# One transposing matmul instead of four for the row maxima of a quad of heads

**Profiler page.** How to read it: one execution, slowest core, us unless ns; L and a number is a source line. 1 busy time by engine, 2 the same in 40 slices (tenths; PEclk the granted TensorE clock), 3 DMA queues, 4 the chain that set the end, 5 groups by cost and what they waited for, 6 DMA issues and landing times. The chain is left out here.

```text
span 1004.5 us, 20601 instructions
## 1 busy us (share of the span) xinstructions
PE 844.3 (84%) x5765; PEld 369.9 (37%) x5765; DVE 738.1 (73%) x1630; ACT 608.1 (61%) x1161; POOL 320.4 (32%) x623
## 2 busy tenths in 40 slices
PE   2079999888888898898823699999999999999994
PEld 1034554444444454454320133333333333333331
DVE  3175877786958787777165788898989798989852
ACT  1136776566656666666520177777777777777783
POOL 3243545454544554535341101121212121212020
PEclk9578999899999999999865599999999999999998
DMA  4422412325242242402145002011020202030000
GB/s 125 120 71 71 121 34 72 94 60 128 65 109 59 57 118 57 118 13 55 26 109 129 2 2 53 20 39 44 15 69 12 70 11 69 11 70 12 3 12 10
DMA packets 53015, 58.68 MB, mean 58 GB/s; under 512 B 8672, under 2 KB 43312, under 8 KB 52912
## 3 DMA queue, kind: packets, MB, share of 16 engines
q1 hardware_dynamic: 51952, 56.68, 22.3%
q10 hardware_dynamic: 960, 0.79, 0.2%
HBM read 29.35 MB, written 27.30 MB: 56 GB/s over the span
## 5 line engine op out<-in xcount | busy, mean ns | idle before, releaser
L856 DVE TENSOR_REDUCE nm<-work 128x1 f32<-128x512 f32 (+3 forms) x864 | 518.8, 660 | 95.7 <-PE work L615 58.8
L761 ACT ACTIVATE E<-st 128x512 f32<-128x512 f32 (+1 forms) x864 | 448.5, 589 | 160.5 <-PE st L634 148.1
L611 PE MATMUL work<-kk,qpad 98*128 98x512 bf16 (+3 forms) x1024 | 341.0, 355 | 39.5 <-DMA kk<-k_scr 15.4
L634 PE MATMUL st<-qpad,kk 101*128 101x512 bf16 (+3 forms) x1024 | 298.0, 347 | 26.8 <-ACT E L761 14.4
L652 PE MATMUL pv<-E,vpad 128*32 128x512 f32 (+3 forms) x2048 | 235.7, 533 | 10.3 <-POOL E L1016 7.4
L611 PEld LDWEIGHTS work<-kk,qpad 98*128 98x128 bf16 x1024 | 101.2, 99 | 179.0 <-DVE nm L856 88.3
L634 PEld LDWEIGHTS st<-qpad,kk 101*128 101x128 bf16 x1024 | 92.0, 99 | 136.7 <-ACT E L761 68.9
L1016 POOL TENSOR_SCALAR_AFFINE_SELECT E<-E 128x512 f32<-128x512 f32 x128 | 81.7, 639 | 159.4 <-ACT E L761 159.0
L615 PE MATMUL work<-tri_sb,id 128*128 128x128 bf16 x512 | 99.4, 224 | 0.0
L1027 POOL CAST nms<-nm 128x16 bf16<-128x16 f32 x64 | 13.0, 203 | 253.0 <-DVE nm L856 253.0
L775 ACT COPY mT<-work 12x512 bf16<-12x512 bf16 x64 | 36.7, 574 | 71.3 <-PE work L623 71.3
(11 more groups left out here) (115 smaller groups left out, 685.9 us busy)
## 6 DMA issues: line engine op xcount, KB each, us to landing
q_scr<-parts SPq DMA_DIRECT2D x192, 64.0 KB, 2.0
k_scr<-parts SPq DMA_DIRECT2D x192, 64.0 KB, 2.0
qpad<-q_scr SPq DMA_DIRECT2D x64, 192.0 KB, 4.8
kk<-k_scr SPq DMA_DIRECT2D x32, 384.0 KB, 6.5
x_all<-x SPq DMA_DIRECT2D x8, 256.0 KB, 5.5
out<-x_all SPq DMA_DIRECT2D x8, 256.0 KB, 2.3
qpad<-mT ACTq DMA_DIRECT2D x64, 12.0 KB
pen<-m_scr SPq DMA_DIRECT2D x8, 80.0 KB, 4.2
```

Source lines behind the costliest of these rows:

```text
L611: mm = nc.tensor.matmul(o, qpad[0:MAX_ROW, par, c, h, i * 128:(i + 1) * 128], kk[0:MAX_ROW, par, p * S:p * S + keys], start=True, stop=not ...
L634: mm = nc.tensor.matmul(bank[:, a * queries:(a + 1) * queries], kk[0:ROWS, par, p * S + kb * 128:p * S + (kb + 1) * 128], qpad[0:ROWS, par ...
L761: nc.scalar.activation(E[:, kb, heads[0]:heads[-1] + 1, 0:queries], src, ACT.Exp, scale=SCALE).then_inc(g["exp_done"], 1)
L856: nc.vector.tensor_reduce(nm[:, m % 2, i, heads[0]:heads[-1] + 1], src, AX.X, ALU.max, negate=True).then_inc(g["max_done"], 1)
```

**Old kernel.**

| what | value |
|---|---|
| time, median of 3 runs (lowest to highest) | 1001.71 us (1000.21 to 1008.14) |
| the profiled execution: its own time, its span | 1006.19 us, 1004.5 us |
| mean granted TensorE clock, share of full speed | 0.933 |
| busy: TensorE matmul, VectorE, ScalarE, GpSimd | 844.3 (84%), 738.1 (73%), 608.1 (61%), 320.4 us (32%) |
| transposes of the parts (L623), TensorE | 256 matmuls, 128*12 128x128, median 219 ns |
| their weight loads (L623) | 256, 128x12, mean 90 ns |
| copy of the parts (L775), ScalarE | 64, 12x512 bf16, mean 574 ns, 36.7 us |
| issue of the transfer (L745), ScalarE's queue | 64, 12 KB each, median 746 ns |

**Reference program.**

```python
def attn(x):                                   # causal
    q, k, v = (split(x @ W.T + b) for W, b in ((Wq, bq), (Wk, bk), (Wv, bv)))
    s = einsum('bhqd,bhkd->bhqk', q, k) / sqrt(8)
    a = softmax(where(tril, s, -9e15))
    return merge(einsum('bhqk,bhkd->bhqd', a, v)) @ Wo.T + bo

def ffn(x):                                    # a second attention, over two classes of tokens
    q, k, v = split3(x @ W_qkv)
    pos = normalised_similarity(q, g_info) > 0.9
    x_pos, x_neg = masked_attn(pos), masked_attn(~pos)     # keys of one class and the first 5 tokens
    return choose(pos, x_pos, x_neg) @ W_proj + b_proj     # the first 5 tokens: the mean of both

x = x + layernorm(attn(layernorm(x)))
x = x + layernorm(ffn(layernorm(x)))
```

**Change tried.** The parts of a quad's maxima, 3 parts x 4 heads x 4 query blocks, are laid as 48 columns side by side in a row of 128 (80 of them zero, set once at the start). One matmul transposes the whole row to 128 partitions x 128 queries. The copy reads 48 partitions x 128 columns where it read 12 x 512, and the transfer takes 48 rows of 256 B to the same place in `qpad`. The order of the 48 columns (part, head, block) is made by the access patterns of GpSimd's operations.

```diff
-        nmr = sb("nmr", [128, 2, NB, 4])
-        nms = sb("nms", [128, 2, NB, 12], BF16)
-        mT = sb("mT", [12, 2, S], BF16)
+        nmr = sb("nmr", [128, 2, 4, NB])
+        nms = sb("nms", [128, 2, 128], BF16)
+        mT = sb("mT", [3 * NB * 4, 2, 128], BF16)
...
+                nc.gpsimd.memset(nms[:].rearrange("p a t -> p (a t)").bitcast(U32), 0).then_inc(v_zero, 1)
                 nc.gpsimd.memset(vpad[:], 0.0).then_inc(v_zero, 1)
-                pool.wait_ge(v_zero, 1)
+                pool.wait_ge(v_zero, 2)
...
                                 pe.wait_ge(g["split"], up("split", step))
-                                for i in range(NB):
-                                    mm = nc.tensor.transpose(bank[0:12, i * 128:(i + 1) * 128], nms[:, m % 2, i, :], id16[:])
-                                mm.then_inc(g["mT_psum"], 1)
+                                nc.tensor.transpose(bank[:, 0:128], nms[:, m % 2, :], id16[:]
+                                                    ).then_inc(g["mT_psum"], 1)
...
-                        act.dma_start(qpad[MAX_ROW:ROWS, (m // 4) % 2, m % 4], mT[:, m % 2, :]
+                        act.dma_start(qpad[MAX_ROW:ROWS, (m // 4) % 2, m % 4].rearrange("t h (i q) -> t h i q", q=128),
+                                      mT[:, m % 2, :]
                                       ).then_inc(g["max_row%d" % (m % 2)], 16)
...
-                                nc.scalar.copy(mT[:, m % 2, :], work[:, banks[0], :].bitcast(BF16)[0:12, 0:512]
+                                nc.scalar.copy(mT[:, m % 2, :], work[:, banks[0], :].bitcast(BF16)[0:3 * NB * 4, 0:128]
                                                ).then_inc(g["mT_ready"], 1)
...
-                                n4, r4 = nm[:, m % 2], nmr[:, m % 2]
-                                part3 = [nms[:, m % 2, :, 4 * t:4 * t + 4] for t in range(3)]
+                                n4, r4 = nm[:, m % 2].rearrange("p i h -> p h i"), nmr[:, m % 2]
+                                part3 = [nms[:, m % 2, 16 * t:16 * t + 16].rearrange("p (h i) -> p h i", h=4) for t in range(3)]
```

**Effect.** New time over old: 1.0044, so close to no change.

The kernel became slower. After the change it takes 1009.31 us (median of 20 runs, 1005.08 to 1015.03), before it 1005.97 us in 20 runs beside them; the ratio is 1.0044 with a 95% interval of 1.0024 to 1.0065, about 4.4 us. The profiled execution after took 1005.68 us with a span of 1003.9 us, which lies near the fast end of its own 20 runs; one trace of each kernel therefore shows where time goes, and not by itself that it goes. Runs more than 1.5% above the fastest of their kernel count as slow and are left out of the ratios and means, three of 85 of the kernel before and seven in the experiments, three of those in e8, whose ratio would be about 1.5 us higher with them.

A forecast was written before the change was run, and what follows sets the result against it. The prediction took TensorE to bound the kernel in both attentions. Gains of 5 us in the second and 3 us in the causal one summed to about 8 us, giving 994 us, range 986 to 1002 us.

The forecast's parts named there:

- The second attention: Second attention, 32 quads: TensorE's shorter queue gives back 0.17 us per quad nearly in full, a gain of 5 us.
- The causal attention: Causal attention: TensorE bounds it too, but waits for VectorE's maxima lose part of the gain, leaving 3 us.
- the transfer in pieces of 256 B: Most causal quads: pieces land later, TensorE waits about half a microsecond, giving 1015 us; slower by over 1% had chance 0.09.
- The copy: ScalarE, both attentions: copy falls from 0.57 to 0.3 us, about 17 us in all, beside the path, counted for little.

The follow-up runs named there:

- e8: The kernel before with one transpose for four in the causal attention alone; ratio to before 1.0013 (0.9977 to 1.0049).

**Why the prediction was wrong.**

The prediction gave 994 us, from a gain of 5 us in the second attention and 3 us in the causal one. The measured ratio is 1.0044 (1.0024 to 1.0065), a loss of 4.4 us. It also started from 1001.71 us, the median of three runs of the kernel before; twenty runs have 1005.97 us, so 4 us of the distance to the measured 1009.31 us are its starting point.

- **The second attention: right.** TensorE is busy there for 214.62 of 220 us, so three transposes fewer shorten it. From its first reduction to its last sum it went from 428.2 to 423.0 us, 0.16 us per quad for the 0.17 us foreseen. With the change made in the second attention alone the kernel took 0.9956 of the time before (0.9923 to 0.9989), 4.4 us faster.
- **The causal attention: the step that failed.** The prediction took TensorE as the bound there too, though it is busy for only 207.40 of 240 us, and counted a gain of 3 us, of 5.5, on the ground that waits for VectorE would take part of it back; a change of TensorE's clock or of its waits without a releaser was not in the sum. The changed kernel against the one with the change in the second attention alone shows the causal attention's share: 1.0044 - 0.9956, a loss of 8.8 us, uncertain by some 4 us. The sign was wrong, and the change would have been a gain without it.
- **The main cause of the measured outcome: fewer transposes in the causal attention gave no time back and cost some.** Putting three idle transposes per quad back there, and nothing else, took the changed kernel from 1.0044 to 0.9991, 5.3 us faster with more work; by the two intervals this is uncertain by some 4 us. With one transpose instead of four in the causal attention as the only change the kernel took 1.0013 (0.9977 to 1.0049): the work taken out is 5.5 us, and neither that nor the predicted 3 us came back, while a cost is not shown by this run alone. With that in both attentions it took 0.9991, although its trace shows a gain of 3.0 us in the second.
- **Where the time went in the traces, by their agreement and not by an isolating run.** The largest single part is at the loop's head near 280 us: TensorE waits there for 4.9 us with the change and for 1.7 us before, and for 4.3 us in both other kernels with one transpose and nothing added. With the three idle transposes put back it is 1.7 us again, so some 3 of the 5.3 us are this wait, an estimate from one trace of each. In ten of the eleven traces these waits end 1.6 to 1.9 us after a 16 KB packet of the queue that the profile lists as `instruction`, which points to code that arrives late, and so to where the loop's code lies rather than to TensorE's work; that is inferred. Elsewhere the time saved was waited away: at one place the wait for VectorE behind the transposes grew from 1.20 to 1.50 us, and over the causal stretch those for the row maxima grew from 10.0 to 12.0 us.
- **What the clock is worth.** The mean granted clock over all runs was 0.934 before, 0.924 with the change, and 0.929 with the causal transposes put back; as time at 1.2 GHz it was 133, 154 and 142 us. The two parts of the change add up in it: fewer causal transposes alone have 12 us more than before (145), small pieces alone 9 us more (142), the change 21 us. Over 82 runs of the kernel before, a run's time rises by 0.33 us with each us at half clock (correlation of time and clock -0.83). The 21 us more would be 7 us by that, an estimate. It is a correlation: longer waits raise both. That the clock is the means by which fewer transposes cost time was not isolated.
- **A second, smaller part: the transfer in pieces of 256 B.** The prediction named it as the strongest way to a slower end, with 1015 us. Small pieces alone took 1.0026 (0.9991 to 1.0061), and the changed kernel with TensorE's work as before in both attentions 1.0028 (0.9998 to 1.0059): about 3 us, likely and not shown beyond doubt. The waits for the transfer did not grow in sum, 12.4 us before and 11.5 us after. The mechanism was right at most in direction.
- **The copy: rightly counted for little.** It fell from 0.57 to 0.26 us, and a short copy alone took 0.9991 (0.9954 to 1.0029).

The Trainium skill describes a case that bears on this, in "TensorE: Matmul & The Clock Gate", section "A second HAM failure mode: psum-queue depth-cycling": in one kernel TensorE idled shortly and often between groups of matmuls, went back and forth between half and full clock and lost throughput by it. The traces here agree in kind: in the causal attention, with its waits of 1 to 4 us, the granted clock is 0.96 to 0.98, and in the second attention from 600 to 960 us, with TensorE busy for nearly 358 of 360 us, it is 1.00 before and after.

What stays open: whether the lower clock causes the loss or goes with it; whether the second wait at the loop's head comes from the place of the code, which a kernel with three instructions that do no work in place of the transposes would tell; how small pieces cost some 3 us without longer waits for them in the traces, though the half clock that goes with them (9 us, 3 us of time by the same estimate) is of that size; and why the same position answers so unevenly, since four more transposes there cost 6.3 us (1.0063, 1.0036 to 1.009) and left the clock at 0.932, while three fewer gave nothing back.

**What to carry to other kernels.**

Count time saved on TensorE only in stages where it is busy without gaps, and look at the granted clock of the stage in short windows first: where it falls below 1.00 again and again, the engine waits, and work taken out may turn into longer waits at a lower clock. A mean over a stage hides this: the second attention has 0.96 from 560 to 780 us, of which only the first 20 us are below 1.00 (0.60). Apply a change by stage when the stages have different limits; here the same edit is worth 4.4 us in one attention and costs 8.8 us in the other. Compare the waits at the head of a loop before and after any change in its number of instructions; here they differ by 3.2 us. And take the clock of every run, not that of the profiled one: 0.933 and 0.928 in the two profiles told much less than 0.934 and 0.924 over all runs.

**What the runs showed that was not expected.**

Idle work can make a kernel faster: 96 transposes that nobody reads took 5.3 us off the changed kernel. It is no rule, as 128 more on the kernel before cost 6.3 us.

The time of one and the same kernel spreads by over 1% on one core: the kernel before took 997.59 to 1014.40 us in 82 runs, and the 20 of them with the lowest clock (mean 0.928) took 7 us more than the 20 with the highest (0.939), 1008.5 and 1001.6 us. A difference of half a per cent is seen here only with a dozen runs and more.

A transfer of 12 KB can take long while the loads of a batch are under way. In the trace after, one was issued at 410.64 us, with such loads issued from 408.38 to 411.08 us, and TensorE got its rows at 417.19 us, after a wait of 2.62 us; the timeline of that place:

```profile
410.64 0.75 ACTq L745 DMA_DIRECT2D qpad<-mT  x1
...
417.19 0.61 PE L634 MATMUL st<-qpad,kk 101*128 101x512 bf16 x2 [2.62 <-DMA qpad<-mT]
```

In the trace before, the same quad's transfer was issued at 405.90 us and its rows were there at 410.81 us, after a wait of 0.98 us. The Trainium skill says in "DMA: Bandwidth & Descriptors", section "Queues, rings and completion order", that an engine serves its queues in turn, a packet at a time; no run here shows the order of the packets.
